# Graph attention and expert layers: the first phase's loads change queues, the experts' weights are staged one expert at a time, and the batch norm vectors are loaded as rows

### What does this kernel compute?

```python
# x (20000, 256) f32; src, dst (10000,) int32, sorted by dst; HID 256 = 4 heads x 64; 8 experts of 256 x 256
def gat_conv(x, src, dst, W, a_s, a_d, b, heads, ch):
    h = (x @ W).reshape(-1, heads, ch)
    al_s = jnp.einsum('nhc,hc->nh', h, a_s); al_d = jnp.einsum('nhc,hc->nh', h, a_d)
    e = leaky_relu(al_s[src] + al_d[dst], 0.2)
    alpha = softmax of e over the edges of each dst
    return segment_sum(alpha[:, :, None] * h[src], dst).reshape(-1, heads * ch) + b
gnn(x) = gat_conv(relu(gat_conv(x, src, dst, W1, ...)), src, dst, W2, ...)
def ffn(x):
    w = softmax(mean(x, axis=0) @ Wr + br)
    h = relu(bn(einsum('bfd,edh->bfeh', x, fW1) + fb1, g1, be1, m1, v1))
    h = relu(bn(einsum('bfeh,ehk->bfek', h, fW2) + fb2, g2, be2, m2, v2))
    return einsum('bfed,fe->bfd', einsum('bfeh,ehd->bfed', h, Wo) + bo, w)
bn(h, g, b, m, v) = g * (h - m) * rsqrt(v + 1e-3) + b
x = x + gnn(layernorm(x));   x = x + ffn(layernorm(x)[None])[0]
```

### What was edited?

Loads: SyncE issues x(0) first and x(1), x(2) after the edge vectors, then most parameters, and in its loop only the window loads; x(3) and on are issued by ScalarE, x(i+3) after it has evicted supertile i. The experts' weights have a staging buffer for one expert; ScalarE issues the loads of the next expert every fourth supertile. Splits into high and low parts are done at the third and fourth supertile of each four. The batch norm vectors are loaded as 80 rows and transposed by TensorE behind the loop, where GpSimd also works out scale and shift; the preparation of W2's score columns, of the router's weights and of bo moves there too. W1's score columns are prepared while the edges are counted.

```diff
-        stage = {n: sb(ctx, f"stage_{n}", [P, NE, KD, FH]) for n in wh}
+        stage = {n: sb(ctx, f"stage_{n}", [P, KD, FH]) for n in wh}
...
+        bn_rows = sb(ctx, "bn_rows", [5 * NE * KH, 2, P])
+        bn_cols = sb(ctx, "bn_cols", [P, 2, 5 * NE * KH])
...
+        def load_x(eng, i, b):
+            if isinstance(i, int) and i == last:
+                eng.dma_start(xin[b][0:TAIL // SUPER], row_view(x, i, TAIL)).then_inc(x_loaded[b], 16)
+            else:
+                eng.dma_start(xin[b][:], row_view(x, i)).then_inc(x_loaded[b], 16)
...
         @block.sync
         def _(sp):
+            load_x(sp, 0, 0)
             sp.wait_ge(const_ready, 1)
...
+            for i in range(1, 3):
+                load_x(sp, i, i)
...
-            def load(i, b, k):
-                wait_count(sp, z_ready, i - 3)
...
-            ring(sp, NSUPER, load, fill_windows, 4)
+            ring(sp, NSUPER, lambda i, b, k: None, fill_windows, 4)
...
         @block.gpsimd
...
             def back(i, b, k):
                 store_before(i, b, k)
-                if in_loop(k) and b > 0:
-                    low_part(k - 1, b - 1)
+                if in_loop(k) and b in (2, 3):
+                    for q in (0,) if b == 2 else (1, 2):
+                        low_part(k - 1, q)
 
             ring(pool, NSUPER, power, back, 4)
+            pool.wait_ge(bn_ready, 1)
...
         @block.scalar
...
+            def load_stage(e):
+                act.wait_ge(stage_used, e * len(names) + 1)
+                for name in names:
+                    act.dma_start(stage[name][:], v[name][bass.ds(e, 1)].rearrange("e (k p) n -> p (e k) n", p=P)).then_inc(stage_loaded, 16)
...
                 for j in range(SUPER):
                     act.wait_ge(h_ready, i * SUPER + j + 1)
                     nc.scalar.activation(hrow[b % 2][:, j, :], hp[j % 2][:, 0:HCOLS], ACT.Copy).then_inc(hrow_ready, 1)
-                if in_loop(k) and b < len(names):
-                    high_part(k - 1, b)
+                if not (isinstance(i, int) and i + 3 > last):
+                    wait_count(act, z_ready, i)
+                    load_x(act, i + 3, (b + 3) % 4)
+                if in_loop(k) and b == 0:
+                    load_stage(k - 1)
+                if in_loop(k) and b in (2, 3):
+                    for q in (0,) if b == 2 else (1, 2):
+                        high_part(k - 1, q)
...
         @block.tensor
...
             ring(pe, NSUPER, transpose_z, project, 4)
+            pe.wait_ge(params_loaded, PARAMS)
+            pe.wait_ge(starts_ready, 1)
+            turn(W2x, KHID, D // P)
+            pe.wait_ge(bn_loaded, 160)
+            for l in range(2):
+                nc.tensor.transpose(cnt_p[:, l * 5 * NE * KH:(l + 1) * 5 * NE * KH], bn_rows[:, l, :], ident[0:5 * NE * KH, 0:5 * NE * KH])
+            pe.wait_ge(att_ready, 5)
...
```

More of the change, by code:

```diff
@@ L212, in phase_edges_and_layer1 @@
         W2T = sb(ctx, "W2T", [P, KHID, D // P, P])
-        stage = {n: sb(ctx, f"stage_{n}", [P, NE, KD, FH]) for n in wh}
+        stage = {n: sb(ctx, f"stage_{n}", [P, KD, FH]) for n in wh}
         Wr_sb = sb(ctx, "Wr_sb", [P, KD, NE])
         bo_all = sb(ctx, "bo_all", [2 * QUAD + NE, D])
-        bn = {n: sb(ctx, f"bn_{n}", [P, NE, KH]) for n in
-              ("fb1", "g1", "be1", "m1", "v1", "fb2", "g2", "be2", "m2", "v2")}
+        bn_names = (("fb1", "g1", "be1", "m1", "v1"), ("fb2", "g2", "be2", "m2", "v2"))
+        bn_rows = sb(ctx, "bn_rows", [5 * NE * KH, 2, P])
+        bn_cols = sb(ctx, "bn_cols", [P, 2, 5 * NE * KH])
+        bn = {n: bn_cols[:, l, q * NE * KH:(q + 1) * NE * KH].rearrange("p (e c) -> p e c", c=KH)
+              for l in range(2) for q, n in enumerate(bn_names[l])}
         bnt = sb(ctx, "bnt", [P, NE, KH])
@@ L222, in phase_edges_and_layer1 @@
         set_p = ps(ctx, "set_p", [P, 512])
[L224 to L227, removed]
+        ends_loaded, W1_loaded, params_loaded, bn_loaded, bn_ready = (
+            S(n) for n in ("ends_loaded", "W1_loaded", "params_loaded", "bn_loaded", "bn_ready"))
+        stage_loaded, stage_used = S("stage_loaded"), S("stage_used")
+        const_ready, pairs_ready, list_stored = (S(n) for n in ("const_ready", "pairs_ready", "list_stored"))
         before_ready, before_used, counted, falls_ready, starts_ready = (
@@ L233, in phase_edges_and_layer1 @@
         h_stored = [S(f"h_stored{b}") for b in range(4)]
-        stats_seen, var_ready, rstd_ready, z_ready, zTp_ready, zT_ready, h_ready, hrow_ready = (
-            S(n) for n in ("stats_seen", "var_ready", "rstd_ready", "z_ready", "zTp_ready", "zT_ready", "h_ready", "hrow_ready"))
+        var_ready, rstd_ready, z_ready, zTp_ready, zT_ready, h_ready, hrow_ready = (
+            S(n) for n in ("var_ready", "rstd_ready", "z_ready", "zTp_ready", "zT_ready", "h_ready", "hrow_ready"))
         stage_split, dve_chain, pool_chain = S("stage_split"), S("dve_chain"), S("pool_chain")
         last = NSUPER - 1
+        EARLY = ECOLS // 4
         names = list(wh)
-        split_in_loop = min(NE, (NSUPER - 1) // 4 - 1)
+        split_in_loop = NE
         assert split_in_loop == (NSUPER - 1) // 4 - 1
@@ L244, in phase_edges_and_layer1 @@
         expert = lambda t, e: t[:, bass.ds(e, 1)].rearrange("p o k n -> p (o k n)")
-        PARAMS = 16 * (KD + KHID + 2 * HEADS + 2 * (D // P) + 7)
+        PARAMS = 16 * (KHID + 2 * (D // P) + 7)
+        def load_x(eng, i, b):
[3 more added lines that the diff above has]
+                eng.dma_start(xin[b][:], row_view(x, i)).then_inc(x_loaded[b], 16)
         block = ctx.enter_context(nc.Block())
@@ L250, in _ @@
         def _(sp):
+            few = ctx.enter_context(nc.allow_non_contiguous_dma(reason='vectors of parameters, once'))
+            load_x(sp, 0, 0)
             sp.wait_ge(const_ready, 1)
@@ L257, in _ @@
                          v["dst"][1 + body:E].rearrange("(p c) -> p c", p=1)).then_inc(ends_loaded, 16)
-            sp.dma_start(edge_list[E:E + TILE, :].rearrange("(o e) t -> o e t", o=1), pad[:]).then_inc(list_stored, 16)
-            def load(i, b, k):
-                wait_count(sp, z_ready, i - 3)
[L262 to L266, removed]
@@ L268, in fill_windows @@
-            def fill_windows(i, b, k):
[L269 to L273, removed]
+            sp.wait_ge(att_ready, 1)
+            for h in range(HEADS):
+                c, r = h * CH // P, h * CH % P
+                sp.dma_start(att[r:r + CH, c, HEADS + h:HEADS + h + 1],
+                             v["ad1"][h:h + 1, :].rearrange("o c -> c o")).then_inc(W1_loaded, 16)
@@ new lines, in _ @@
+            for i in range(1, 3):
+                load_x(sp, i, i)
+            sp.dma_start(edge_list[E:E + TILE, :].rearrange("(o e) t -> o e t", o=1), pad[:]).then_inc(list_stored, 16)
+            sp.wait_ge(pairs_ready, 1)
+            sp.dma_start(edge_list[0:E, :].rearrange("(p c) t -> p c t", c=ECOLS), pairs[:]).then_inc(list_stored, 16)
+            for k in range(KHID):
+                sp.dma_start(W2x[:, k, 0:D], v["W2"][k * P:(k + 1) * P, :]).then_inc(params_loaded, 16)
+            for s, a in enumerate((v["as2"], v["ad2"])):
+                for k in range(D // P):
+                    sp.dma_start(att2[:, k, s:s + 1], a[0:1, k * P:(k + 1) * P].rearrange("o c -> c o")).then_inc(params_loaded, 16)
@@ new lines, in _ @@
+            sp.dma_start(v["b1_col"][:], v["b1"].rearrange("(k c) -> c k", c=P)).then_inc(params_loaded, 16)
+            sp.dma_start(v["b2_row"][:], v["b2"].partition_broadcast(P)).then_inc(params_loaded, 16)
+            sp.dma_start(v["br_row"][:], v["br"].partition_broadcast(P)).then_inc(params_loaded, 16)
+            sp.wait_ge(att_ready, 2)
+            for n in range(3):
+                sp.dma_start(bo_all[n * QUAD:n * QUAD + NE, :], v["bo"]).then_inc(params_loaded, 16)
+            sp.dma_start(Wr_sb[:], v["Wr"].rearrange("(k p) e -> p k e", p=P)).then_inc(params_loaded, 16)
@@ L274, in fill_windows @@
+            for l in range(2):
+                for q, name in enumerate(bn_names[l]):
+                    sp.dma_start(bn_rows[q * NE * KH:(q + 1) * NE * KH, l, :],
+                                 v[name].rearrange("e (c p) -> (e c) p", p=P)).then_inc(bn_loaded, 16)
+            sp.wait_ge(list_stored, 32)
+            sp.wait_ge(starts_ready, 1)
+            def fill_windows(i, b, k):
                 for j in range(NT // NSUPER):
@@ L282, in _ @@
                 sp.wait_ge(h_stored[b], 16 * (NSUPER // 4))
+            sp.wait_ge(params_loaded, PARAMS)
         @block.gpsimd
@@ L292, in _ @@
             nc.gpsimd.memset(pad[:, :, 1:2], NOWHERE)
-            nc.gpsimd.memset(eps_half[:], -0.5)
+            nc.gpsimd.memset(eps_half[:], -0.5).then_inc(stage_used, 1)
             nc.gpsimd.memset(ident[:], 0.0).then_inc(pool_chain, 1)
@@ L300, in _ @@
             nc.gpsimd.tensor_copy(pairs[:, :, 1], ends[:, 1, :]).then_inc(pairs_ready, 1)
[L303 to L316, removed]
             def low_part(e, q):
```

(130 more changed lines are left out.)

### Where does the old version spend its time?

The page is one execution under the profiler, slowest core; times in us unless marked ns, Lnnn a source line. Parts: engine busy times, 40 slices in busy tenths (PEclk is TensorE's granted clock), DMA queues, the critical chain, the costliest instruction groups (busy, mean ns, idle before and its releaser), DMA issues.

```text
span 4041.6 us, 60272 instructions
## 1 busy us (share of the span) xinstructions
PE 3690.1 (91%) x20743; PEld 3168.8 (78%) x20743; DVE 2547.7 (63%) x6038; ACT 2153.9 (53%) x3545; POOL 603.5 (15%) x552
## 2 busy tenths in 40 slices
PE   7768888666759999999999999999999999999999
PEld 5657666555647888888888888888888888888888
DVE  6547777588885656565565655656555565656564
ACT  3433444100005666666666666666666666666666
POOL 3444333466630000000000000000000000000000
PEclk9989999655568999999999999999999999999999
DMA  7554554466640000000000000000000000000000
GB/s 195 173 171 127 146 153 135 137 198 205 185 148 16 11 12 22 12 22 11 22 12 11 22 12 22 11 12 22 11 22 12 22 11 12 22 11 22 12 8 11
DMA packets 195509, 242.21 MB, mean 60 GB/s; under 512 B 55916, under 2 KB 164930, under 8 KB 195274
## 3 DMA queue, kind: packets, MB, share of 16 engines
q1 hardware_dynamic: 144154, 167.28, 13.3%
q0 software_dynamic: 21120, 64.41, 5.0%
q10 hardware_dynamic: 30000, 7.07, 0.9%
HBM read 154.42 MB, written 84.29 MB: 59 GB/s over the span
## 4 chain that ended last, share of the span: by engine, by line
PE 68%; issue 1%; ACT 1%; DVE 0%; DMA 0%; POOL 0%; ACTq 0%; DVEq 0%
PE e_u L1256 43%; PE e_y L1284 22%; PE e_misc L1235 1%; PE e_misc L1229 1%; PE e_misc L1222 1%; PE e_misc L1247 0%; PE e_misc L1241 0%; ACT e_h L1113 0%; ACT e_h_hi L1113 0%; DMA e_xin<-x_table 0%; DVE e_h_lo L1188 0%; DVE e_stats L1138 0%; DVE e_z L1148 0%; DVE e_z_lo L1154 0%; ACT e_z_hi L1100 0%
## 5 line engine op out<-in xcount | busy, mean ns | idle before, releaser
L1188 DVE TENSOR_TENSOR e_h_lo<-e_h,e_h_hi 128x512 fp32r<-128x512 f32 (+1 forms) x1280 | 873.3, 682 | 1095.6 <-ACT e_h_hi L1113 1095.6
L1113 ACT ACTIVATE e_h<-e_u,bn_shift,bn_scale 128x512 f32<-128x512 f32 (+1 forms) x1280 | 986.6, 771 | 815.8 <-PE e_u L1256 815.8
L1113 ACT ACTIVATE e_h_hi<-e_u,bn_shift,bn_scale 128x512 fp32r<-128x512 f32 (+1 forms) x1280 | 975.2, 762 | 0.0
L1284 PE MATMUL e_y<-Wo_hi,e_h_hi 128*128 128x256 f32 x2512 | 702.6, 280 | 2.2 <-DVE e_h_lo L1188 2.2
L1284 PE MATMUL e_y<-Wo_lo,e_h_hi 128*128 128x256 f32 x2512 | 700.9, 279 | 0.0
L1284 PE MATMUL e_y<-Wo_hi,e_h_lo 128*128 128x256 f32 x2512 | 700.6, 279 | 0.0
L1256 PE MATMUL e_u<-e_h_hi,fW_hi 128*128 128x512 f32 (+1 forms) x1280 | 512.1, 400 | 32.8 <-issue 27.6
L1207 DVE SCALAR_TENSOR_TENSOR e_acc<-e_y,e_share,e_acc 128x256 f32<-128x256 f32 x1256 | 519.8, 476 | 2.4 <-PE e_y L1284 2.4
L1256 PE MATMUL e_u<-e_h_hi,fW_lo 128*128 128x512 f32 (+1 forms) x1280 | 500.8, 391 | 0.0
L1256 PE MATMUL e_u<-e_h_lo,fW_hi 128*128 128x512 f32 (+1 forms) x1280 | 500.0, 391 | 0.0
L1256 PE MATMUL e_u<-e_z_hi,fW_lo 128*128 128x512 f32 (+1 forms) x1280 | 500.0, 391 | 0.0
(11 more groups left out here) (163 smaller groups left out, 4466.8 us busy)
## 6 DMA issues: line engine op xcount, KB each, us to landing
h_table<-hrow POOLq DMA_DIRECT2D x40, 528.0 KB, 3.7
g_own<-h_table SPq DMA_DIRECT2D x20, 1056.0 KB, 10.1
h_table<-g_res SPq DMA_DIRECT2D x20, 1032.0 KB, 7.0
g_own<-h_table SPq DMA_DIRECT2D x20, 1032.0 KB, 9.9
x_table<-g_res SPq DMA_DIRECT2D x20, 1024.0 KB, 5.5
xin<-in_x SPq DMA_DIRECT2D x39, 512.0 KB, 3.8
e_xin<-x_table SPq DMA_DIRECT2D x39, 512.0 KB, 3.6
out<-e_acc SPq DMA_DIRECT2D x39, 512.0 KB, 2.8
```

The costliest lines, as they stand in the source:

```text
L1113: ins = nc.scalar.activation(o[:, c, 0:last_w], up[l][:, c, 0:last_w], ACT.Relu, bias=shift[l][:, e, c:c + 1], scale=scale[l][:, e, c:c + 1])
L1188: nc.vector.tensor_tensor(h_lo[l][:, c, 0:w], h[l][:, c, 0:w], h_hi[l][:, c, 0:w].bitcast(F32), ALU.subtract).then_inc(lo_ready[l], 1)
L1284: ins = nc.tensor.matmul(yp[:, j, :], hh[:, c, j * P:(j + 1) * P], ww[:, e, c, :], start=(n == 0), stop=(n == len(terms) - 1))
```

### What were the times without the change?

| | |
|---|---|
| runs | 4051.3, 4048.18, 4050.2 us; median 4050.2 |
| span of the profiled execution | 4041.6 us |
| TensorE busy in it | 3690.1 us (91%) |
| VectorE, ScalarE, GpSimd busy | 63%, 53%, 15% |
| first projection of the first phase starts | 48.15 us |
| last projection of the first phase ends | 277.4 us |
| first instruction of the next phase | 285.10 us |
| granted clock of TensorE, ten slices of 101 us | 0.9 0.9 0.8 0.9 0.9 0.9 0.9 0.5 0.5 0.6 (tenths, cut off) |

### Did it help?

New time over old: 1.0706, so slower.

The changed kernel takes 4335.91 us (median; 4331.18 to 4346.14) against 4050.75 us for the kernel before in the same job: ratio 1.0706, 95% interval 1.0687 to 1.0726, so 285 us slower. The prediction was 4365 us (4280 to 4435).

A forecast was written before the change was run, and what follows sets the result against it. A serial ring through late x loads was to bound the first phase: 37 rounds x 14.6 = 540 us, next phase near 611 instead of 285.10, +326, a little taken off. Predicted 4365 us, range 4280 to 4435.

The forecast's parts named there:

- The main cause: First-phase loop: each projection waits for an x load issued after the projection before it, a ring without lookahead, 37 serial rounds.
- Pace before: First-phase loop before the change: SyncE's issue of four window loads and one x load sets the pace, some 5.9 us per supertile.
- Size of the round: First-phase loop after the change: one round from projection to next projection takes 12.2 us, 14.6 us with a low clock.
- low clock: TensorE's bursts in the first-phase loop: transposes cost 0.9 us and the projection 1 to 3 us more per round.
- Both terms: First-phase round: 12.2 us for the chain at full clock, and the low clock's addition, giving 14.6 us.
- The prediction's sum: Whole kernel: next phase starts near 611 us instead of 285.10, +326 us; later phases unchanged.
- a little taken off: Whole kernel: a little less than the +326 us, since the clock may recover within a burst; 4365 us predicted.
- The first projection: Start of the first-phase loop: at about 41 us, as ScalarE is no longer busy issuing weight loads until 45.
- 16 us were forecast: End of first phase: projections end at 595, next phase near 611; transposes and copies about 5 us, GpSimd operations 9 us.
- The other side: First-phase loop: if x loads run ahead, rounds fall to about 5.4 us, kernel near 4025 us; chance of faster 0.03.
- staging one expert at a time: Expert weight loads in the first-phase loop: staging them one expert at a time hides in the idle time; no size given.

### Why was the prediction right, and where a size was off?

**The main cause.** The changed kernel issues the load of x(i+3) only behind the last eviction of supertile i, while VectorE takes the moments of i+3 ahead of normalising i+2, and TensorE transposes i+2 ahead of projecting i+1. With that order each projection waits for a load issued after the one before it. The loop's round went from 6.1 to 13.7 us on average (between issues of x); from the first projection's start to the last one's end it takes 561.3 - 41.1 = 520 us instead of 277.4 - 48.15 = 229 us. Shown by two runs: the kernel before, with nothing but one more wait that issues x(i+3) behind the last eviction of supertile i, took 4357.3 us against 4038.8 (21 us above the changed kernel: SyncE issues x 0.4 us later behind the eviction, x is used 3.67 us after its issue, and the loop starts 5.9 us later); the changed kernel with x issued one projection earlier, on the same queue, took 4215.1 us, a ratio of 1.044 instead of 1.071.

**Pace before.** The prediction said that SyncE's issue loop of four window loads and one x load set the pace at 5.9 us. The trace before agrees: VectorE waits 2.46 us for x in the round read, and between one x load and the next SyncE spends 4.75 us on four window loads.

```profile
158.44 0.34 SPq L266 DMA_DIRECT2D xin<-in_x  x1
...
159.66 4.75 SPq L277 DMA_DIRECT2D windows<-edge_list  x4
...
164.61 0.34 SPq L266 DMA_DIRECT2D xin<-in_x  x1
```

No run took the window loads away to test it, and the change couldn't profit from relieving that queue. In the changed kernel x is used 3.3 us after it is issued, so the landing is not slower, only later. By the Trainium skill, "DMA: Bandwidth & Descriptors", section "Anatomy of one DMA — SWDGE (gpsimd) path", a transfer costs about 2.0 us fixed plus its bytes over 436 GB/s; that page's sum for 512 KB is an estimate of 3.2 us, for another way of issuing than here, and the trace is close to it with 3.3 from issue to use.

**Size of the round.** The prediction put it at 12.2 us at full clock and 14.6 with a low clock; it was 13.6 in the round read and 13.7 on average. Both terms were too large. At full clock the chain is 11.8 us on average, measured with 14 extra matmuls per round that keep TensorE busy, and 11.5 in the round read of that run. There the 0.7 us less than forecast come from two places. The last eviction's 0.39 us and an issue of 0.3 us had been charged, but the load is issued about 0.16 us after that eviction starts, ahead of its end; and x was used 3.17 us after its issue instead of 3.39. The low clock costs 1.9 us per round on average, not 2.4: in the changed kernel the transposes take 1.77 us until the projection starts instead of 0.93 us, and the projection 4.86 us until its last eviction instead of 3.76 us. The granted clock is 0.50 (1.2 GHz) in the first 3 us of a burst, 0.71 in the 2 us that follow and 0.97 at its end. The miss of 0.9 us per round is some 32 us over the 37 serial rounds. The prediction's sum came to 4376 us and its forecast, with a little taken off, to 4365; the kernel took 4336.

**The clock's share.** With TensorE kept busy the kernel took 4262.9 us and the second phase began at 507.6 instead of 579.1 us: 71.5 us, a quarter of the 294 us, is low clock, and goes away when TensorE doesn't wait idle; 37 rounds at 1.9 us come to about the same. The Trainium skill, "TensorE: Matmul & The Clock Gate", section "HAM oscillation — how this bites in real kernels", tells of loops whose wait for a transfer between short bursts makes every burst start cold; this trace agrees, with 0.50 at the start of the burst after 7 us of idleness.

**Start and end.** The first projection was forecast at about 41 us and started at 41.08 (48.15 before), since ScalarE no longer issues weight loads until 45 us: in the kernel before it issued them until 45.75 us and evicted its first transposes at 47.08. From the last projection to the next phase 16 us were forecast and 17.8 measured (7.7 before): transposing the batch norm vectors and 9.1 us of GpSimd operations (564.47 to 573.52) now stand behind the loop. The sum closes: 291 in the loop, -7 at its start, +10 at its end, 294.

**The other side.** The prediction priced the kernel without the serial chain at about 4025 us, with rounds of 5.4 us. That step was wrong as far as two runs reach. With x one projection ahead the kernel took 4215.1 us and its rounds 10.4 us on average, since at two of four supertiles the high part waits for the evictions, the low part for the high part and the power for rstd for the low part: 5.1 us from last eviction to transposes at the third. With the high parts one supertile earlier too it took 4118.6 us with rounds of 7.9 us, still 1.020 of the kernel before. The prediction also let staging one expert at a time hide in the idle time; in the changed kernel it did, under the wait for x; with x earlier it no longer did. The figure of 4025 us was TensorE's own round plus some time for GpSimd's subtractions, and overlooked both this chain and the expert weights issued ahead of an x load, which then is used 6.0 to 7.4 us after its issue, with the DMA engines busy 0.97 to 1.06 of the time. How the rest of that 2% divides, between such late loads, the low clock (0.87 on average in that loop, 0.97 before) and the 10 us at the end, was not taken apart.

### What carries over to other kernels?

Before a load moves to another engine's queue, write down what that engine has to finish first, and follow the ring round: if the load's issue stands behind one round's work and the next round's work waits for its data, the loop becomes serial. The four x buffers here didn't prevent it. The price is the whole round trip, and the low clock of TensorE on top. A second chain can hide beneath the first, so undo one and read the trace again.

### What did the runs show of the hardware that I had not expected?

- 14 matmuls of no use per round made the kernel faster, 4262.9 us with them; TensorE ran at a granted clock of 0.98 to 1.00 in the loop instead of 0.74 to 0.76.
- An x load issued behind three weight loads of 256 KB on the same queue, while a store of 528 KB was also under way, was used 7.4 us after its issue, and 6.0 us in another run, against 3.3 us alone. The DMA engines were busy 0.97 to 1.06 of the time meanwhile.
- A DMA issue of ScalarE's queue came 0.16 us after the start of an activation of 0.39 us that stood ahead of it in program order, so it didn't wait for that activation's end. Where SyncE issued the load and waited for that activation's semaphore, the issue came 0.58 us after its start.
